# Convolution of two FFN tiles folded into TensorE's products, Silu read from PSUM, weight Signs moved earlier on ScalarE

**Profiler page.** How to read it: one execution, slowest core, us unless ns; L and a number is a source line. 1 busy time by engine, 2 the same in 40 slices (tenths; PEclk the granted TensorE clock), 3 DMA queues, 4 the chain that set the end, 5 groups by cost and what they waited for, 6 DMA issues and landing times.

```text
span 74.5 us, 1500 instructions; the slowest of 8 cores (72.7 to 74.5 us)
## 1 busy us (share of the span) xinstructions
PE 65.7 (88%) x546; PEld 49.4 (66%) x546; DVE 52.0 (70%) x150; ACT 36.9 (49%) x83; POOL 25.2 (34%) x40
## 2 busy tenths in 40 slices
PE   4999999899999999999999999959889989578620
PEld 2385564899968889889678667827677665165500
DVE  1040267599900557799997599999987999999740
ACT  3401007960629972453099637997869873204000
POOL 7800036295498000302032035143222125902500
PEclk9999999999999999999999999999999999999999
DMA  1899999982000000000000000000000000000033
GB/s 14 270 134 273 295 303 315 353 315 83 0 0 0 0 0 9 0 0 4 0 0 9 0 4 0 0 0 0 0 9 0 0 0 0 0 0 0 1 75 76
DMA packets 3137, 4.74 MB, mean 64 GB/s; under 512 B 229, under 2 KB 2041, under 8 KB 3131
## 3 DMA queue, kind: packets, MB, share of 16 engines
q1 hardware_dynamic: 2892, 4.49, 21.1%
q10 hardware_dynamic: 239, 0.16, 0.9%
HBM read 4.37 MB, written 0.28 MB: 62 GB/s over the span
## 4 chain that ended last, share of the span: by engine, by line
PE 59%; DVE 29%; issue 4%; ACT 3%; POOL 1%; DVEq 1%
PE pair L275 14%; PE pair L223 7%; PE pair L229 7%; PE pair L247 5%; PE pair L290 5%; PE pair L255 5%; DVE sl L774 4%; PE pair L345 3%; DVE hq L817 3%; PE pair L303 3%; PE pair L273 3%; DVE sl L778 2%; PE pair L390 2%; DVE sl L788 2%; DVE u L810 2%
## 5 line engine op out<-in xcount | busy, mean ns | idle before, releaser
L223 PE MATMUL pair<-idle 128*128 128x512 bf16 x48 | 16.6, 428 | 0.9 <-DVE idle L825 0.9
L345 PE MATMUL pair<-xdT,w 128*128 128x138 f32 x64 | 10.8, 291 | 1.8 <-DVE sl L778 0.9
L275 PE MATMUL pair<-k,qblk 128*128 128x69 f32 x80 | 12.3, 288 | 0.0
L345 PEld LDWEIGHTS pair<-xdT,w 128*128 128x128 f32 x64 | 9.3, 190 | 4.0 <-DVE sl L778 2.3
L275 PEld LDWEIGHTS pair<-k,qblk 128*128 128x128 f32 x80 | 11.6, 192 | 0.0
L950 POOL TENSOR_TENSOR qblk<-q,small 128x552 f32<-128x552 f32 x6 | 7.5, 1274 | 3.2 <-ACT q L490 3.2
L697 DVE TENSOR_REDUCE mx<-pair 128x5 f32<-128x345 f32 x8 | 4.1, 510 | 5.8 <-PE pair L275 5.8
L529 ACT ACTIVATE sl<-pair,small,taps_w 128x138 f32<-128x138 f32 x16 | 7.2, 461 | 1.6 <-PE pair L345 1.6
L273 PE MATMUL pair<-causal,rows 69*128 69x69 bf16 x40 | 7.9, 198 | 0.0
L223 PEld LDWEIGHTS pair<-idle 128*128 128x128 bf16 x48 | 4.9, 107 | 4.3 <-issue 1.6
L958 POOL TENSOR_TENSOR h<-att,yb 69x256 f32<-69x256 f32 x4 | 2.9, 722 | 13.3 <-DVE att L714 13.2
(11 more groups left out here) (92 smaller groups left out, 124.3 us busy)
## 6 DMA issues: line engine op xcount, KB each, us to landing
xin<-in_x SPq DMA_DIRECT2D x4, 256.0 KB, 6.4
w<-in_w1T SPq DMA_DIRECT2D x1, 1024.0 KB, 11.1
w<-in_w2T SPq DMA_DIRECT2D x1, 1024.0 KB, 12.8
wqk<-in_wqkT SPq DMA_DIRECT2D x1, 512.0 KB, 7.9
wv<-in_wvT SPq DMA_DIRECT2D x1, 256.0 KB, 8.4
fb<-in_bands SPq DMA_DIRECT2D x1, 181.5 KB
big<-in_late SPq DMA_DIRECT2D x1, 162.5 KB, 7.8
out<-res SPq DMA_DIRECT2D x1, 128.0 KB
```

Source lines behind the costliest of these rows:

```text
L223: pe.matmul(bank[at], idle[:].broadcast_to((P, P)), idle[:].broadcast_to((P, 512)), start=True, stop=True, skip_group_check=True)
L275: mm = pe.matmul(bk[:, c * T:(c + 1) * T], qblk[:, m, j, c * P:(c + 1) * P], k[:, m, tok(j)], start=False, stop=c == QC - 1, skip_group_ch ...
L345: mm = pe.matmul(bank[FFN_BANKS[n % len(FFN_BANKS)]][:, 0:width(g)], w1[:, c, m * P:(m + 1) * P], xdT[:, c, toks(g)], start=c == 0, stop=c ...
```

**Timings so far.**

| what | before |
|---|---|
| median of 3 runs | 76.75 us (76.74 to 76.76) |
| profiled execution's own time | 76.43 us |
| its span, slowest core (all cores) | 74.5 us (72.7 to 74.5) |
| TensorE matmul busy | 65.7 us, 88% |
| VectorE busy | 52.0 us, 70% |
| ScalarE busy | 36.9 us, 49% |
| GpSimd busy | 25.2 us, 34% |
| stretch 49 to 53 us, busy of 4.00 | TensorE 3.04, VectorE 3.80, ScalarE 3.34, GpSimd 1.44 |
| stretch 57 to 61 us, busy of 4.00 | TensorE 3.96, VectorE 3.90, ScalarE 3.33, GpSimd 1.38 |
| last weight Sign on ScalarE | from 45.40 us, 1.15 us long |

**Task.**

```python
h = wavelet_low(wavelet_low(x, h0), h0)          # two strided depthwise filters: 256 -> 131 -> 69 tokens
h = h + attention(layernorm(h), W, b)            # causal, 16 heads of 16
h = h + ffn(layernorm(h))

def ffn(x):                                      # 256 -> 1024 -> 256
    h = bit_linear(x, w1)                        # tokens rounded to 8 bits, weights to -1, 0, 1 times a mean
    h = depthwise_conv1d(h.transpose(0, 2, 1), conv_w, conv_b)   # 3 taps over the tokens, padding 1
    h = silu(h.transpose(0, 2, 1))
    return bit_linear(h, w2)                     # each token is rounded by its largest hidden value
```

**Patch.** Hidden tiles 6 and 7 of both groups are folded. GpSimd multiplies their rounded w1 by each of the three taps (a new input, the taps spread over the partitions), and TensorE makes six products for such a tile, two for each tap, with the left and right ones shifted by a token. ScalarE then takes Silu with the bias straight from PSUM. No idle product follows a folded tile in the first group and in the first six of the second. The tiles run in the order 0, 1, 6, 2, 3, 7, 4, 5, and the transposes of the tokens' third batch, the maxima and the waits follow that order. Three Signs of the weights run earlier on ScalarE.

```diff
-SLOTS = ((0, 1, 2, 3, 5, 6, 7, 8), (0, 1, 2, 3, 5, 6, 8, 9))
-
-
-def build(nc, x, bands, early, late, wqkT, wvT, w1T, w2T, out):
+PLAIN, FOLDED = 6, 2
+ORDER = (0, 1, 6, 2, 3, 7, 4, 5)
+SLOTS = ((0, 1, 2, 3, 7, 8, 5, 6), (0, 1, 2, 3, 8, 9, 5, 6))
...
+        def place(g, m):
+
+            return g * FK + ORDER.index(m)
+
+        def ffn_bank(g, m):
+
+            return bank[FFN_BANKS[place(g, m) % len(FFN_BANKS)]][:, 0:width(g)]
...
+            sp.dma_start(fold[:].rearrange("p m k n -> p (m k n)"), folds).then_inc(c_fold, 16)
...
+                n = place(g, m)
+                if n == 0:
                     pe.wait_ge(xdT_done, GROUPS[g][1])
                     pe.wait_ge(w1_done, 2)
                     pe.wait_ge(p_done, UNITS)
+                if m == 0 and g:
+                    pe.wait_ge(xdT_done, GROUPS[g][1])
                 if n == len(FFN_BANKS) - 1:
                     pe.wait_ge(o_att, B)
                 if n >= len(FFN_BANKS):
                     former = n - len(FFN_BANKS)
-                    if former % 2:
-                        pe.wait_ge(cv_left, former + 1)
+                    fg, fm = former // FK, ORDER[former % FK]
+                    if fm >= PLAIN:
+                        pe.wait_ge(fl_done, FOLDED * fg + fm - PLAIN + 1)
+                    elif fm % 2:
+                        pe.wait_ge(cv_left, PLAIN * fg + fm + 1)
                     else:
-                        pe.wait_ge(cv_right, former // 2 + 1)
-                for c in range(CK):
-                    mm = pe.matmul(bank[FFN_BANKS[n % len(FFN_BANKS)]][:, 0:width(g)], w1[:, c, m * P:(m + 1) * P], xdT[:, c, toks(g)],
-                                   start=c == 0, stop=c == 1)
+                        pe.wait_ge(cv_right, (PLAIN * fg + fm) // 2 + 1)
+                to = ffn_bank(g, m)
+                if m < PLAIN:
+                    for c in range(CK):
+                        mm = pe.matmul(to, w1[:, c, m * P:(m + 1) * P], xdT[:, c, toks(g)], start=c == 0, stop=c == 1)
+                else:
+                    pe.wait_ge(wf_done, m - PLAIN + 1)
+                    of_b = to.rearrange("p (b t) -> p b t", t=T)
+                    for c in range(CK):
+                        pe.matmul(to, wf[:, m - PLAIN, 1, c], xdT[:, c, toks(g)], start=c == 0, stop=False, skip_group_check=True)
+                    for c in range(CK):
+                        xg = xdT[:, c, toks(g)].rearrange("p (b t) -> p b t", t=T)
+                        pe.matmul(of_b[:, :, 1:T], wf[:, m - PLAIN, 0, c], xg[:, :, 0:T - 1], start=False, stop=False, skip_group_check=True)
+                        mm = pe.matmul(of_b[:, :, 0:T - 1], wf[:, m - PLAIN, 2, c], xg[:, :, 1:T], start=False, stop=c == 1,
+                                       skip_group_check=True)
                 mm.then_inc(f1_pe, 1)
...
             turn_xd(1)
             keep_clock(1, 0)
-            for m in range(4):
+            for m in ORDER[:5]:
                 hidden(0, m)
-                keep_clock(1, 0)
-            keep_clock(3, 0)
+                keep_clock(1 if m < PLAIN else 0, 0)
+            keep_clock(1, 0)
             turn_xd(2)
-            for m in range(4, FK):
+            for m in ORDER[5:]:
                 hidden(0, m)
-                keep_clock(1, 0)
+                keep_clock(1 if m < PLAIN else 0, 0)
             turn_xd(3)
-            for m in range(6):
+            for m in ORDER[:6]:
                 hidden(1, m)
-                keep_clock(1, 0)
+                keep_clock(1 if m < PLAIN else 0, 0)
             turn_max(0)
-            keep_clock(1, 0)
-            for m in range(6, FK):
+            for m in ORDER[6:]:
                 hidden(1, m)
                 keep_clock(1, 0)
...
+            def folded_silu(g, m):
+
+                act.wait_ge(f1_pe, place(g, m) + 1)
+                act.activation(sl[:, SLOTS[g][m], toks(g)], ffn_bank(g, m), ACT.Silu, bias=small[:, CB + m:CB + m + 1],
+                               scale=wmean[:, 0:1]).then_inc(fl_done, 1)
...
-                if n == UNITS // 2:
-                    keep_v(1)
                 if n == 3:
                     sign_weights(0, 0)
                 if n == 4:
                     sign_weights(0, 1)
+                    sign_weights(1, 0)
+                    keep_v(1)
                 if n == 5:
-                    sign_weights(1, 0)
+                    sign_weights(1, 1)
             keep_o(B - 1)
             keep_xd(1)
-            sign_weights(1, 1)
             act.activation(unused[:], ones[0:1, 0:1], ACT.Silu)
-            for m in range(4):
-                middle_tap(0, m)
-                if m % 2:
-                    right_tap(0, m // 2)
+            middle_tap(0, 0)
+            middle_tap(0, 1)
+            right_tap(0, 0)
+            folded_silu(0, 6)
+            middle_tap(0, 2)
+            middle_tap(0, 3)
+            right_tap(0, 1)
+            silu(0, 0)
             keep_xd(2)
-            silu(0, 0)
+            folded_silu(0, 7)
             middle_tap(0, 4)
             middle_tap(0, 5)
             right_tap(0, 2)
             silu(0, 1)
-            middle_tap(0, 6)
-            middle_tap(0, 7)
-            right_tap(0, 3)
             keep_xd(3)
             silu(0, 2)
             middle_tap(1, 0)
             middle_tap(1, 1)
             right_tap(1, 0)
-            silu(0, 3)
+            folded_silu(1, 6)
             middle_tap(1, 2)
             middle_tap(1, 3)
             right_tap(1, 1)
             silu(1, 0)
+            folded_silu(1, 7)
             middle_tap(1, 4)
             middle_tap(1, 5)
-            right_tap(1, 2)
             silu(1, 1)
-            middle_tap(1, 6)
-            middle_tap(1, 7)
             keep_scale()
             silu(1, 2)
-            silu(1, 3)
...
-                dve.wait_ge(sl_done, ((2, 4), (6, 7, 8))[g][n])
+                dve.wait_ge(sl_done, ((2, 3), (5, 5, 6))[g][n])
                 if n:
+                    dve.wait_ge(fl_done, FOLDED * (g + 1))
...
             side_taps(0, 2)
-            side_taps(0, 3)
             running_max(0, 0)
             side_taps(1, 0)
             running_max(0, 1)
             side_taps(1, 1)
-            side_taps(1, 2)
             hidden_scale(0)
             running_max(1, 0)
-            side_taps(1, 3)
+            side_taps(1, 2)
...
-                pool.wait_ge(sl_done, n + 1)
+                if n < PLAIN // 2:
+                    pool.wait_ge(sl_done, n + 1)
+                else:
+                    pool.wait_ge(fl_done, FOLDED)
...
+            def fold_taps(n):
+
+                pool.wait_ge(w1_done, 2)
+                if n == 0:
+                    pool.wait_ge(c_fold, 16)
+                m = PLAIN + n
+                pool.tensor_tensor(wf[:, n], w1[:, :, m * P:(m + 1) * P].unsqueeze(1).broadcast_to((P, 3, CK, P)),
+                                   fold[:, n].unsqueeze(2).broadcast_to((P, 3, CK, P)), ALU.mult).then_inc(wf_done, 1)
...
+                if j < FOLDED:
+                    fold_taps(j)
+            for i in range(PLAIN // 2):
                 add_tap(0, i)
-            for i in range(FK // 2 - 1):
+            for i in range(PLAIN // 2 - 1):
```

More of the change, by code:

```diff
@@ L49, with build @@
 SAVES = 5
-SLOTS = ((0, 1, 2, 3, 5, 6, 7, 8), (0, 1, 2, 3, 5, 6, 8, 9))
-def build(nc, x, bands, early, late, wqkT, wvT, w1T, w2T, out):
+PLAIN, FOLDED = 6, 2
+ORDER = (0, 1, 6, 2, 3, 7, 4, 5)
+SLOTS = ((0, 1, 2, 3, 7, 8, 5, 6), (0, 1, 2, 3, 8, 9, 5, 6))
+def build(nc, x, bands, early, late, wqkT, wvT, w1T, w2T, folds, out):
     with ExitStack() as ctx:
@@ L74, in build @@
         w2 = sb("w2", [P, FK, C])
+        fold = sb("fold", [P, FOLDED, 3, P])
+        wf = sb("wf", [P, FOLDED, 3, CK, P])
         w2q = sb("w2q", [P, FK, C], BF16)
@@ L144, in build @@
         c_taps, c_early, c_late = sem("c_taps"), sem("c_early"), sem("c_late")
-        c_wqk, c_wv, c_w1, c_w2 = sem("c_wqk"), sem("c_wv"), sem("c_w1"), sem("c_w2")
+        c_wqk, c_wv, c_w1, c_w2, c_fold = sem("c_wqk"), sem("c_wv"), sem("c_w1"), sem("c_w2"), sem("c_fold")
         x_in = [sem(f"x_in{j}") for j in range(B)]
@@ L151, in build @@
         w_first, w_abs, w_sum, w_tot, w_mean, cw_done = sem("w_first"), sem("w_abs"), sem("w_sum"), sem("w_tot"), sem("w_mean"), sem("cw_done")
-        w_scaled, w1_done, w2_done = sem("w_scaled"), sem("w1_done"), sem("w2_done")
+        w_scaled, w1_done, w2_done, wf_done = sem("w_scaled"), sem("w1_done"), sem("w2_done"), sem("wf_done")
         y_pe, y_shift, y_stat, y_mean = sem("y_pe"), sem("y_shift"), sem("y_stat"), sem("y_mean")
@@ L168, in build @@
         f1_pe, cv_mid, cv_copy, cv_add, cv_left, cv_right = sem("f1_pe"), sem("cv_mid"), sem("cv_copy"), sem("cv_add"), sem("cv_left"), sem("cv_right")
+        fl_done = sem("fl_done")
         sl_done, amx_done, amxT_pe, f_scale = sem("sl_done"), sem("amx_done"), sem("amxT_pe"), sem("f_scale")
@@ L190, in all_dve @@
         def all_dve(g, i):
```

(50 more changed lines are left out.)

**Estimate beforehand.** VectorE was taken to set the pace from the attention's end to the last running maximum, TensorE close behind. Longer tiles delay that maximum by 2.2 us, less 0.5 us for VectorE's lighter load: 78.4 us, range 76.6 to 79.3 us.

**Effect.** Slower: a run takes 5.7% more time than it did.

The changed kernel takes 81.62 us (median of four runs, 81.08 to 82.38) against 76.75 us before. The ratio is 1.0569 with a 95% interval from 1.0544 to 1.0595; it leaves out two runs in which one die ran at a lower clock, so the time to explain is 1.0569 x 76.75 = 81.1 us, a loss of 4.4 us.

A forecast was written before the change was run, and what follows sets the result against it.

The forecast's parts named there:

- the folding on GpSimd should fit into its gaps: GpSimd's products of weights and taps: expected to fit into GpSimd's idle gaps, with no time added for them.
- the longer TensorE tiles: Both groups on TensorE: each folded tile adds 0.72 us; the last maximum ends 2.2 us later before any deduction.
- A folded tile was priced at 1.4 us: TensorE: a folded tile takes three times a plain tile's 0.47 us and drops an idle product of 0.22 us.
- The start of the second group: TensorE's second group starts about 1.0 us later than 54.35 us, the fourth batch's copy queuing behind later taps on ScalarE.
- the last maximum: VectorE's last running maximum, ending at 64.77 us before, would end 2.2 us later, before 0.5 us is taken off.
- the last middle tap: Second group: two folded tiles add 1.4 us, about 0.5 us filling TensorE's waits; the tap moves from 60.91 to about 62.8 us.
- the maxima behind it: Second group: the first running maximum waits for a Silu behind the last middle tap; taps and maxima follow, some 0.3 us more.
- the 0.5 us taken off for VectorE's lighter load: End of the kernel: VectorE's lighter load should recover some of the 2.2 us delay, so 0.5 us was deducted.
- the 1.8 us of side taps: VectorE, both groups: three side-tap operations fewer in each group, 6 x 0.31 = 1.8 us.
- the Signs bring nothing: ScalarE ahead of the first tap: moving the Signs brings nothing by itself, since VectorE's normalisation decides when it reaches that tap.

**Why the prediction was right in direction and too small by half.**

The kernel became slower, as forecast, but 78.4 us with a range up to 79.3 us was forecast, and the changed kernel takes 81.1 us. The loss of 4.4 us has two causes of about equal size. GpSimd's two products hold up VectorE, and TensorE and its clock behind it: without them the changed kernel takes 78.84 us, 2.3 us less. TensorE's longer tiles make the other 2.2 us. The prediction had the second and not the first.

- **Missed: GpSimd's two long products hold up VectorE.** The step that failed is that the folding on GpSimd should fit into its gaps and so cost nothing. It does fit between GpSimd's own tasks, but VectorE's normalise operation, 0.40 us in the kernel before, took 1.90 and 1.65 us: both times it ended 0.14 to 0.16 us after the GpSimd instruction beside it. Put alone into the kernel before, the two products made 78.42 us of 76.61 us. Left out of the changed kernel, they left 78.84 us. Cut into twelve short ones, with everything computed, 78.45 us. The Trainium skill, page "SBUF — State Buffer", section "Who interferes with whom", says that VectorE's scalar operations in their fast two-port mode share a port pair with GpSimd, and that the later of the two is blocked until the other's instruction has ended. The trace agrees, with 1.90 us for 0.40 us, and so does the cut into short instructions, with 0.55 and 0.69 us; that the normalise operation runs in that mode is not shown. The kernel before had shown the delay too: a normalise operation of 0.91 us beside a GpSimd addition of 0.72 us. That row was at hand and was not asked what two instructions of about 2 us would do.
- **What made it dear: TensorE's wait and its clock.** VectorE's delay reached TensorE as a wait of 1.23 us, 0.16 us before, at the last score transposes. Behind it the granted clock on the slowest core was 0.50, 1.2 GHz, in the 4 us from 44 to 48 us, with TensorE busy all through. With idle products in that wait, and VectorE still held up, the kernel took 80.09 us: 1.0 us of the loss is the clock. The prediction had no term for the clock, since it saw no new wait on TensorE there. The Trainium skill, page "TensorE: Matmul & The Clock Gate", section "What's actually happening", says that a throttle follows how busy TensorE has been and knows two states, half and full rate; the windows with 0.50 and 1.00 agree.
- **Right: the longer TensorE tiles cost 2.2 us.** A folded tile was priced at 1.4 us and takes 1.40 us. The start of the second group was put 1.0 us later and the last maximum 2.2 us later; without GpSimd's products the trace has 1.10 us and 2.18 us, and the kernel 2.2 us. That the sum came out so closely is in part luck: from the second group's start the last middle tap was to move by 0.9 us and moved by 0.67 us, and the maxima behind it by 0.3 us and moved by 0.41 us. With the extra products taken away too, the new order kept and the clock held by idle products, it took 76.58 us against 76.64 us before, so the products and not the order make this part.
- **Wrong: the 0.5 us taken off for VectorE's lighter load.** Nothing of it came back: without GpSimd's products the kernel lost the whole 2.2 us. Most of the 1.8 us of side taps that VectorE no longer has turned into waits on ScalarE's taps and Silus: in the run with the extra products taken away they are 2.1 us in sum, against 0.8 us in the kernel before.
- **Right: the Signs bring nothing.** Moved alone they made 76.66 us against 76.61 us.

On cores that keep their clock the parts add up. From the start of the first batch's normalise operation to the end of the last running maximum the kernel before takes 29.0 us. GpSimd's products put alone into it make 30.5 us of that, 1.5 more; the longer tiles without GpSimd's products make 31.2 us, 2.2 more; both together, in the changed kernel, 32.7 us, 3.7 more. On its slowest core, whose clock fell, it is 34.0 us, another 1.3.

**What to carry to other kernels.**

When work is given to GpSimd, look not only at whether it fits into GpSimd's idle time, but at which VectorE operations run beside it: if a row already shows one lengthened next to a GpSimd instruction, a longer instruction can lengthen it by all that is left of that instruction (here by 1.50 and 1.25 us beside instructions of 2.12 and 1.80 us), and cutting it into short ones can undo most of that (here to 0.15 and 0.29 us). Moving taps from VectorE to TensorE did not pay here: three times the products on two tiles of eight cost 2.2 us, and six side taps less brought nothing, since VectorE then waited for ScalarE. An experiment that takes work from TensorE can lower its clock and so hide its own answer: two products for each folded tile took 78.29 us with the clock fallen, and 76.58 us with idle products in the wait. Read the granted clock first.

**What the runs showed of the hardware that was not expected.**

Cutting 3.92 us of GpSimd work into twelve instructions made it 5.47 us long and the kernel 2.7 us faster. One wait of 1.23 us after a long busy stretch was followed by half the clock on some cores and not on others of the same execution: means from 0.948 to 1.000, with spans of 79.3 and 76.2 us at the ends. Of these 3.1 us, 1.8 us had come about ahead of the wait and 1.3 us behind it. A wait of 1.89 us, in the run with two products for each folded tile, went with a lower mean clock on all eight cores of the profiled execution.
